# Attention: where GpSimd prepares a half group, ahead of or behind the weighting of the context

**Profile.** How to read it: one execution, slowest core, us unless ns; L and a number is a source line. 1 busy time by engine, 2 the same in 40 slices (tenths; PEclk the granted TensorE clock), 3 DMA queues, 4 the chain that set the end, 5 groups by cost and what they waited for, 6 DMA issues and landing times. The chain is left out here.

```text
span 1087.6 us, 18619 instructions
## 1 busy us (share of the span) xinstructions
PE 1027.9 (95%) x6437; PEld 810.1 (74%) x6437; DVE 789.9 (73%) x1789; ACT 674.4 (62%) x1235; POOL 505.2 (46%) x457
## 2 busy tenths in 40 slices
PE   7999999989999997799999999999889999999997
PEld 5433333347788986699988998899789778888997
DVE  5789989936766856898999989999567465333843
ACT  4478878856644346788787887787456344333454
POOL 3243331214058561667777677767506000537544
PEclk9989999999999998899999999999999999999999
DMA  3533434205214300362113221221011123555100
GB/s 92 90 64 58 74 45 72 74 2 175 78 63 137 54 1 11 113 193 64 55 64 102 70 64 54 87 75 41 4 36 28 44 57 89 158 157 164 65 20 20
DMA packets 80633, 79.28 MB, mean 73 GB/s; under 512 B 29320, under 2 KB 67676, under 8 KB 80540
## 3 DMA queue, kind: packets, MB, share of 16 engines
q1 hardware_dynamic: 80228, 77.66, 27.0%
q10 hardware_dynamic: 312, 0.43, 0.3%
HBM read 65.51 MB, written 1.28 MB: 61 GB/s over the span
## 5 line engine op out<-in xcount | busy, mean ns | idle before, releaser
L682 ACT ACTIVATE attn_probs<-attn_rows_k 128x512 f32<-128x512 f32 x256 | 134.6, 606 | 39.0 <-PE attn_rows_k L533 38.5
L770 DVE TENSOR_REDUCE attn_row_max<-s_sum 128x1 f32<-128x512 f32 x171 | 112.0, 683 | 17.0 <-PE s_sum L519 14.3
L533 PE MATMUL attn_rows_k<-attn_q_stack,attn_k_stack 50*128 50x512 f32 x256 | 96.1, 463 | 5.7 <-ACT attn_probs L682 5.6
L2865 DVE TENSOR_TENSOR late_mids<-late_mids,late_bank 128x512 f32<-128x512 f32 (+1 forms) x50 | 34.4, 687 | 78.4 <-PE late_bank L67 75.4
L65 PE MATMUL late_bank<-net_x_part_low,late_w_T 128*128 128x512 f32 (+1 forms) x192 | 77.9, 406 | 0.0
L66 PE MATMUL late_bank<-net_x_part_low,late_w_T 128*128 128x512 f32 (+1 forms) x192 | 76.1, 396 | 0.0
L67 PE MATMUL late_bank<-net_x_part_low,late_w_T 128*128 128x512 f32 (+1 forms) x192 | 76.0, 396 | 0.0
L519 PE MATMUL s_sum<-attn_k_stack,attn_q_stack 48*128 48x512 f32 x171 | 72.8, 469 | 2.3 <-DMA attn_q_stack<-s_part 1.3
L1530 POOL TENSOR_TENSOR gold_mids<-gold_mids,s_later 128x512 f32<-128x512 f32 x32 | 52.0, 1663 | 46.2 <-DMA s_later<-gold_weights 46.2
L2770 ACT ACTIVATE late_mids<-late_bank 128x512 f32<-128x512 f32 (+1 forms) x50 | 29.9, 597 | 69.6 <-PE late_bank L67 69.6
L2966 POOL TENSOR_TENSOR late_mids<-late_mids,late_raw_w_T_last 128x512 f32<-128x512 f32 x22 | 29.2, 1350 | 90.5 <-DMA late_raw_w_T_last<-top_weights 88.5
(11 more groups left out here) (459 smaller groups left out, 3504.0 us busy)
## 6 DMA issues: line engine op xcount, KB each, us to landing
lin_mix<-decay_sums SPq DMA_DIRECT2D x16, 512.0 KB, 4.0
lin_q_dec<-decay_sums SPq DMA_DIRECT2D x16, 512.0 KB, 5.1
s_later<-gold_weights SPq DMA_DIRECT2D x16, 256.0 KB, 3.5
attn_k_stack<-s_part SPq DMA_DIRECT2D x30, 128.0 KB, 3.5
s_raw_ring<-in_L_ffn_Wg SPq DMA_DIRECT2D x12, 256.0 KB, 2.8
s_raw_ring<-in_L_ffn_Wu SPq DMA_DIRECT2D x12, 256.0 KB, 3.1
attn_q_stack<-s_part SPq DMA_DIRECT2D x32, 64.0 KB, 2.4
gold_raw_w_down<-in_L_ffn_Wd SPq DMA_DIRECT2D x1, 2048.0 KB, 13.0
```

Source lines behind the costliest of these rows:

```text
L533: pe.matmul(ps_k[n % 3][:, :], k_stack[rows, h % SLOTS, t * P:(t + 1) * P], q_stack[rows, h % SLOTS, :], start=True, stop=True).then_inc(s ...
L682: act.activation(probs[:, kk % PB, side * HALF:(side + 1) * HALF], ps_k[n % 3][:, :], ACT.Exp)\
L770: dve.tensor_reduce(row_max[:, tile, half:half + 1], ps_q[n % 3][:, :], axis=AX, op=ALU.max)\
```

**Old kernel.**

| | before |
|---|---|
| time, median of 3 runs | 1092.18 us |
| profiled execution, its own time | 1089.38 us |
| its span in the trace | 1087.6 us |
| mean granted TensorE clock | 0.984 |
| TensorE busy | 1027.9 us (95%) |
| VectorE busy | 789.9 us (73%) |
| ScalarE busy | 674.4 us (62%) |
| GpSimd busy | 505.2 us (46%) |
| from the combined maxima of head 0 to those of head 15 | 40.9 to 213.9 us |

**Computes.**

```python
Xn = (X - mu) * jax.lax.rsqrt(var + LN_EPS) * ln_w + ln_b
qkv = jnp.einsum('bsd,df->bsf', Xn, W_in)
Q, K, V = jnp.split(qkv, 3, axis=-1)
...
Q, K = (_rope(Q), _rope(K))
scores = jnp.einsum('bhqd,bhkd->bhqk', Q, K) / jnp.sqrt(jnp.float32(Dh))
probs = jax.nn.softmax(scores, axis=-1)
ctx = jnp.einsum('bhqk,bhkd->bhqd', probs, V)
```

**Patch.** In the loop of GpSimd over the heads the call of prepare moves from behind weigh_ctx to ahead of it. The bodies of both functions stay, and so does every semaphore wait. In heads 0 to 2 no weigh_ctx is called, so the order of operations differs in heads 3, 7 and 8 (half groups 3, 4 and 5).

```diff
                 for h in range(NH):
                     split_maxima(h)
+                    if h in PREPARED_AFTER:
+                        prepare(PREPARED_AFTER[h])
                     if h >= 3:
                         weigh_ctx(h - 3)
-                    if h in PREPARED_AFTER:
-                        prepare(PREPARED_AFTER[h])
                     if h >= 2:
                         add_ctx(h - 2)
```

**After the run.** Change in run time: -0.42%.

The kernel after the change takes 1087.81 us (median of 20 executions, 1084.69 to 1094.51), the kernel before in the same series 1092.80 us (20 executions, 1088.31 to 1098.54). The ratio of the two is estimated at 0.9958, 95% interval 0.9943 to 0.9973: 4.6 us faster, 3.0 to 6.2 us by the interval (the two medians alone are 5.0 us apart).

What follows compares the result with a forecast made beforehand. TensorE and VectorE, feeding each other through three score banks, were taken to bound the attention's score stage. Stalls of 3.1 us plus 0.4 us for the clock gave 1092.2 - 3.5 = 1088.7 us, range 1086.8 to 1091.3.

Steps and rivals of the forecast that it cites:

- that term: Score stage, behind heads 3, 7 and 8: three stalls of 1.05, 1.02 and 1.07 us go, 3.1 us in all.
- The step on VectorE's hold: Behind heads 3 and 8: VectorE's combination is held until GpSimd's last subtraction is through, costing 1.05 and 1.07 us.
- The step on the clock: Head behind head 8, at granted clock 0.86: loses about 1.5 us more; a quarter, 0.4 us, counted as gain.
- The strongest way to the other side: Heads 3, 7, 8: reciprocal held behind 1.28 us GpSimd operations, clock down longer, 1094.4 us; chance of slower 0.05.
- The starts: GpSimd in heads 3, 7 and 8: preparation starts about 5 us earlier, weighting about 2 us later.

**Why the prediction was right, and where it wasn't.**

The change makes the kernel 4.6 us faster (medians 1087.81 against 1092.80 us, ratio 0.9958, interval 0.9943 to 0.9973). 1088.7 us were forecast, 3.5 us less than before, in a range of 1086.8 to 1091.3. Below, head n is the time from the combined maxima of head n to those of head n+1; undisturbed it is 10.95 us.

**The main cause** is that three stalls of about 1.05 us go, one behind each of heads 3, 7 and 8, so that heads 4, 8 and 9 took 12.0 us where the clock stayed up. In heads 3, 7 and 8 GpSimd waited 3.9 to 4.8 us for VectorE's reciprocal, prepared the half group only behind the weighting, and came to its last subtraction within 0.1 us of VectorE's combination of the next head's maxima. With the preparation ahead of the weighting it ends 2.85 us before that in head 7 (130.33 against 133.18 us). From the combined maxima of head 3 to those of head 10 the kernel before takes 79.77 us in a trace in which the clock stays up, the kernel after 76.62 us in two traces: 3.15 us. The forecast had 3.1 us for this, so that term was right in size. With the order changed in head 7 alone only the stall behind it went (head 8 took 10.95 us, head 9 still 11.99), with it changed in head 8 alone only the one behind that (head 9 took 10.95 us, head 8 still 11.99).

**The step on VectorE's hold** told half of the cause. The prediction put 1.05 and 1.07 us, behind heads 3 and 8, down to VectorE being held in the combination behind GpSimd's subtraction, and only the stall behind head 7 down to a late split of the maxima. With the old order and the combination written as a reduction, nothing held VectorE (0.17 us in place of 1.22 and 1.24), and the kernel gained hardly anything: TensorE waited 1.10 and 1.08 us for the late split instead, heads 4 and 9 still took 11.84 and 11.82 us, and the ratio to the kernel before was 0.9991 (0.9974 to 1.0007). The size came out right because hold and late split come from the same late subtraction and overlap; a change that had taken away the hold alone would have been forecast wrong by the same step. The hold is no harmless bystander either: with a product on GpSimd that only takes time laid over the combination in six heads of the kernel after, holds of 3.13 us in all (0.6 us at most each) lengthened those heads by 3.16 us, with no wait of TensorE for the split. So either one delays the pipeline by itself, the late split by 0.9 us and a hold of 0.6 us by its length, and where they overlap they are not paid twice. The change removes both, since it takes away their common cause. The Trainium skill, in SBUF — State Buffer, section "SBUF: two separate sides", says that VectorE and GpSimd share a pair of ports as an exclusive lock for a whole instruction, which a VectorE operation needs if it has two SBUF inputs and the GpSimd operation reads SBUF. The traces agree: in the kernel before, behind head 3, the combination with two inputs, begun at 88.44 us, ended at 89.66, and GpSimd's subtraction at 89.64; the reduction with one input took 0.17 us inside such a subtraction.

**The step on the clock** failed. In the trace of the kernel before, head 9 ran at a granted clock of 0.86 and was 1.5 us longer; the forecast counted a quarter of it, 0.4 us, as a gain of the change. The fall doesn't go with the stalls: a second trace of the kernel before has the same three stalls and a clock of 1.00 there (the head takes 11.99 us, not 13.55), and the kernel with the reduction, with stalls of 0.87 to 1.05 us behind the same heads, has a clock of 1.00 there too (head 9 takes 11.82 us). These traces give no ground for a term above zero.

**The strongest way to the other side** was that the reciprocal, now inside the preparation, would be held by a GpSimd operation of 1.28 us in each of the three heads and the clock fall for longer, 1094.4 us in all. It was given little weight, since by the offsets the reciprocal would fall just ahead of the last subtraction. The weight was right and the reason wrong: the preparation waits about 1 us for the transfer of the swapped rows, so in all three heads the reciprocal falls inside the sum of the preparation, in head 7 at 127.59 us, where the sum runs on GpSimd from 126.69 to 127.97 us, and it still takes 0.19 us:

```profile
127.59 0.19 DVE L784 RECIPROCAL attn_inv<-attn_whole 128x8 f32<-128x8 f32 x1
```

It has one input and is not held.

**The starts.** The preparation was to start about 5 us earlier; in head 7 it starts 4.2 us earlier by its place in the head (6.00 us behind the combination before, 1.82 after), in head 8 5.1 us. The wait of 1.01 us for the transfer was overlooked; it costs nothing, because GpSimd is idle again, for 1.38 us, before the next head's maxima. The weighting was to come about 2 us later, and in head 7 comes 2.6 us later (5.63 and 8.27 us behind the combination). No head from 3 to 9 is longer for it.

**What stays open.** The 4.6 us measured are more than the 3.15 us of the stalls, though these lie inside the interval of 3.0 to 6.2 us. The mean granted clock of the executions is 0.980 after (20 executions) and 0.977 before (19 executions, measured at another time, beside the experiments), and a run is slower the lower its clock. A straight line for time against mean clock, common to 59 executions of four kernels, puts them at 0.980 to 1091.1 us (before), 1091.4 us (old order with the reduction), 1091.0 us (new order with those six products) and 1088.3 us (after), each with a standard error of 0.3 to 0.4 us. By this the change is worth 2.9 us at equal clock, with a standard error of 0.4, in keeping with 3.15; the rest of the 4.6 us goes with the clock, and no run shows that the change raises it. Why the clock was a little higher in the other kernels' executions, the one with the three stalls among them (0.980), was not found; the stalls don't explain it.

**What to carry to other kernels.**

A delay that the trace shows as one engine's longer instruction can hide another wait of nearly the same length behind it; ask what would end last if the visible one were gone, and look for the cause that both have in common. On an in-order engine, work whose inputs are ready goes ahead of work that waits for a result, as long as the later consumer of the second has time: here 3.9 to 4.8 us of waiting were filled with it. A fall of the granted clock in one trace is no part of a change's sum until a second trace has it at the same place.

**What the runs showed of the hardware that was not expected.**

A product on GpSimd of a 128x900 tensor with itself took 1.69 us, 1.9 ns a column; with two different operands of 128x512 each it took 1.28 us, 2.5 ns a column. The two differ in width as well as in their operands, and which of it makes the difference was not separated.

The combination written as a reduction and the reciprocal ran inside operations of GpSimd on SBUF without being held (0.17 and 0.19 us). The combination on two SBUF operands was held each time it started behind such an operation, until that was through (started 0.08 us behind it, for head 4 of the kernel before, it took 1.22 us); where it started 0.07 us ahead of it, for head 8, it took its usual 0.17 us.

The mean granted clock of one and the same kernel lay between 0.973 and 0.985 from execution to execution, and its time between 1084.7 and 1094.5 us: the slowest runs are among those with the lowest clocks, and this spread of 9.8 us is three times the 3.15 us of the stalls.
